# Expert tiles in two passes: the first 16 from the counts of six router rounds, the last round among tiles 4 to 10

## The chip, the core and the metric

The kernel runs on one core of one Trainium2 chip, as one program. Its five engines each have their own instruction queue and work it off strictly in order: TensorE (PE, whose weight loads the profile lists as PEld), VectorE (DVE), ScalarE (ACT), GpSimd (POOL) and SyncE (SP), which only issues transfers. They wait for each other through semaphores alone. The metric is the device time of one execution in microseconds (us).

## The reference

The reference is one pre-norm decoder layer on x of 16 x 256 x 128 floats. Each sub-layer's output is added to x:

```
x = x + attention(layernorm(x))                 # windowed, compressed and selected parts, 8 heads
x = x + cross_attention(layernorm(x), context)  # 16 heads of 8, 64 context rows before the 256 own ones
x = x + moe(layernorm(x))

# moe
probs = softmax(x @ Wg + bg)                    # 8 experts
top   = top_k(probs, 2)                         # the other six get weight 0, the two are normalised
out   = sum over the two: weight * (gelu(x @ W1[e] + b1[e]) @ W2[e] + b2[e])   # 128 -> 512 -> 128
```

There are 4096 rows, so 8192 pairs of a row and an expert.

## The kernel before

Self-attention runs first, then cross attention, then the expert stage. All of x stays in on-chip memory as 32 tiles of 128 rows (`x_all`).

**Cross attention** works on 16 batches of two tiles each, two batches to a round of the loop (`pe_round`, `dve_round`, `act_round`, loop variable i). A batch has 16 heads h. At every head each engine issues the steps that the code lists for that h, so the queues are written out by hand. TensorE computes scores two heads at a time (`pe_both`), VectorE takes their maxima (`dve_max`, L764 and L765) and writes the shifts (`dve_shift`), TensorE transposes these (`pe_shift`, L782), ScalarE takes the exponential (L826), and TensorE multiplies by the values (L837). `tail` projects the result and adds it to x; VectorE's addition there (L893) signals `x_done`.

**The router** (class `Router`) takes 4 tiles a round, 8 rounds. A round goes through the engines in turn: VectorE's statistics (`stats_of`), GpSimd's reciprocal root (`pool_rstd`, L286) and normalisation (`normalise`, L159), TensorE's transposes (`pe_transposes`, L225), ScalarE's copy (`act_x32`, L261), TensorE's logits (`pe_logits`, L231), VectorE's shift (`shift`, L166 to L168), ScalarE's exponential (`act_exp`, L265), VectorE's two best experts (`pick_two`, L176 to L184), TensorE's ranks (`pe_ranks`: how many earlier pairs have gone to the same expert), VectorE's row numbers (`positions`, L191 to L197). From these GpSimd computes the gates (`pool_gates`, L294 to L298) and scatters the normalised rows, each with its number and its gate, into a table in HBM, `sorted_rows` (`pool_scatter`, L307: 8 indirect transfers a round). Each expert owns 4096 rows of that table. `macc` keeps the running counts of all rounds. Rounds 0 to 6 are set among the heads of the cross attention that follows their tiles: round i - 1 runs in loop round i. Round 7 (tiles 28 to 31) has nothing left to run beside; its steps stand behind the last batch on each queue.

**The tables.** When round 7 has its positions, `pe_counts` (L250) brings the final counts to every partition and `tables` (L200 to L218) computes, for each of 39 tiles of 256 rows, its expert (`tabE`) and its first row in `sorted_rows` (`tabR`). An expert has as many tiles as its rows fill, the last one padded; 39 is the most that can be needed, and tiles left over read a row of padding.

**The expert stage** (class `Experts`) works off the 39 tiles. Every engine first waits for the tables (L383, L414, L453, L484), and reads the numbers of eight tiles at a time into registers (`values`, L340). SyncE, after all scatters have landed (L485), loads a tile's rows into one of four buffers (L492). TensorE transposes them into PSUM bank 4 or 5 by turns (`pe_tile`, L354), ScalarE copies the high half in 16 bits (`act_high`, L402), VectorE the low half, the row numbers and the gates (`dve_low`, L430 to L432). TensorE's first products are 12 matmuls (`pe_first`, L366 to L368), ScalarE adds the bias and takes gelu for each of four columns (`act_gelu`, L409), TensorE's second products are 16 matmuls (`pe_second`, L378). VectorE adds the bias and multiplies by the gate (`dve_rows`, L444 and L447), and GpSimd scatters the result by row number to HBM (L478, two indirect transfers a tile), out of four buffers whose transfers VectorE waits for. On TensorE's queue the order is: transposes of tile t + 2, first products of t + 1, second products of t. At the end `combine` adds the two expert rows of each row to x and stores it.

PSUM has eight banks; in cross attention 4 to 7 are called O, Z, X and Y. The buffers of cross attention and of the router share memory with those of the expert stage.

## Time and profile before

| what | us |
|---|---|
| median of 3 runs | 1169.58 (1169.28 to 1175.8) |
| the profiled execution | 1170.67 |
| its span, first to last instruction | 1168.9 |

| engine | busy us | share of the span |
|---|---|---|
| TensorE matmuls | 981.7 | 84% |
| VectorE | 821.3 | 70% |
| ScalarE | 580.3 | 50% |
| GpSimd | 406.0 | 35% |

The times in the rows count from the first instruction of the profiled execution. The difference between its time and its span, 1.8 us, lies around the program. Busy shares are means over stages with different limits; the stages are read separately in the rows below. The granted clock is the clock that TensorE was given, as a share of 2.4 GHz; 0.50 is 1.2 GHz.

### The profile page before, as it was taken

The numbers are of one execution on the slowest core, as the hardware profiler recorded it, in microseconds if no ns is written. First come the engines' busy times: TensorE is split into PE (matmuls) and PEld (weight loads), VectorE is DVE, ScalarE is ACT, GpSimd is POOL, SyncE is SP. The second block draws the span as 40 slices with busy tenths as digits, with TensorE's granted clock in tenths as the row PEclk, the third lists the DMA queues.
The fourth block names the chain that finished last, engine by engine and source line by source line (L and its number), as shares of the span: only waits on it lengthen the run. The fifth ranks groups of instructions, "written<-read, shape, count | busy, mean of one in ns | idle before, by whom it ended". The sixth has DMA issues, their size and how long they took to land.

```text
span 1168.9 us, 33739 instructions
## 1 busy us (share of the span) xinstructions
PE 981.7 (84%) x13530; PEld 729.4 (62%) x13530; DVE 821.3 (70%) x2710; ACT 580.3 (50%) x1301; POOL 406.0 (35%) x530
## 2 busy tenths in 40 slices
PE   3799999999999999975888888888888883499991
PEld 1567777777777777753555555655555552399991
DVE  6699999999999999753567677777677762244444
ACT  1355555555555555431456556655556561255550
POOL 7533333333333322103112244343425325355562
PEclk9999999999999999995899899999899996699996
DMA  5000000000000009998000000000000000222216
GB/s 128 1 4 9 2 11 2 11 3 11 2 11 2 11 2 206 177 177 134 1 2 2 7 16 18 4 20 2 20 2 20 13 9 19 57 76 77 81 56 216
DMA packets 61240, 47.46 MB, mean 41 GB/s; under 512 B 6317, under 2 KB 55376, under 8 KB 60576
## 3 DMA queue, kind: packets, MB, share of 16 engines
q1 hardware_dynamic: 56496, 36.71, 15.9%
q0 software_dynamic: 4592, 8.60, 2.2%
q8 instruction: 110, 1.80, 0.7%
q14 instruction: 42, 0.34, 0.1%
HBM read 17.57 MB, written 28.64 MB: 40 GB/s over the span
## 4 chain that ended last, share of the span: by engine, by line
PE 53%; DVE 30%; ACT 6%; issue 5%; POOL 3%; DMA 2%; SPq 1%; POOLq 0%; DVEq 0%; ACTq 0%
PE ps L378 6%; PE ps L754 4%; PE ps L1708 3%; DVE x_mneg L765 3%; PE ps L837 3%; PE ps L804 3%; PE ps L666 3%; PE ps L1689 2%; PE ps L748 2%; DVE x_mneg L764 2%; DVE a_mixm L1770 2%; ACT x_E L826 2%; PE ps L1453 2%; PE ps L1720 2%; DVE a_mneg L1645 2%
## 5 line engine op out<-in xcount | busy, mean ns | idle before, releaser
L826 ACT ACTIVATE x_E<-ps 128x512 f32<-128x512 f32 x256 | 152.5, 612 | 97.0 <-PE ps L804 97.0
L764 DVE TENSOR_REDUCE x_mneg<-ps 128x2 f32<-128x384 f32 x128 | 71.3, 557 | 89.4 <-PE ps L748 89.0
L754 PE MATMUL ps<-x_QM,x_KT 32*128 32x256 f16 (+2 forms) x768 | 101.3, 238 | 30.2 <-ACT x_E L826 20.0
L1697 ACT ACTIVATE a_E<-ps 128x512 f32<-128x512 f32 x128 | 77.8, 608 | 56.0 <-PE ps L1689 56.0
L765 DVE TENSOR_REDUCE x_mneg<-ps 128x2 f32<-128x640 f32 x128 | 104.1, 814 | 0.0
L478 POOL DMA_INDIRECT expert_rows<-f_ost,f_idu x78 | 76.8, 984 | 66.1 <-DVE f_ost L447 53.0
L1599 POOL TENSOR_TENSOR a_rope<-a_qraw,rope_sb 128x144 f32<-128x144 f32 x32 | 15.7, 491 | 237.3 <-ACT a_sq L1545 237.3
L754 PEld LDWEIGHTS ps<-x_QM,x_KT 32*128 32x128 f16 x768 | 53.2, 93 | 67.5 <-ACT x_E L826 26.3
L1727 ACT COPY a_OT<-ps 128x448 f32<-128x448 f32 x65 | 34.6, 532 | 116.9 <-PE ps L1708 116.9
L1112 POOL TENSOR_TENSOR x_rstd<-x_ve,minus_half 128x2 f32<-128x2 f32 x16 | 11.5, 720 | 213.4 <-DVE x_ve L622 213.4
L1689 PE MATMUL ps<-a_QT,a_KT 128*128 128x64 f16 (+2 forms) x1280 | 79.6, 210 | 0.0
L378 PE MATMUL ps<-W2f,f_h 128*128 x624 | 75.9, 275 | 0.0
L804 PE MATMUL ps<-maskk_x,identB 128*128 128x64 bf16 (+1 forms) x768 | 74.6, 207 | 0.0
L837 PE MATMUL ps<-x_E,x_V 128*10 128x256 f32 (+2 forms) x1560 | 72.8, 322 | 0.5 <-ACT x_E L826 0.5
L378 PEld LDWEIGHTS ps<-W2f,f_h 128*128 128x128 f32 x624 | 72.7, 192 | 0.4
L1708 PE MATMUL ps<-a_E,a_V 128*64 128x64 f32 (+2 forms) x1300 | 72.4, 258 | 0.1
L307 POOL DMA_INDIRECT sorted_rows<-r_rows,r_posu x64 | 62.7, 980 | 20.7 <-issue 20.7
L1689 PEld LDWEIGHTS ps<-a_QT,a_KT 128*128 128x128 f16 x1280 | 67.4, 99 | 0.0
L444 DVE TENSOR_TENSOR f_o<-ps,b_all 128x256 f32<-128x256 f32 x39 | 16.6, 424 | 72.0 <-issue 62.2
L409 ACT ACTIVATE f_h<-ps,b_sb 128x256 f32<-128x256 f32 x156 | 61.5, 476 | 5.6 <-PE ps L368 1.5
L1606 POOL TENSOR_TENSOR a_rq<-a_ms,minus_half 128x16 f32<-128x16 f32 (+1 forms) x32 | 57.4, 1812 | 4.2 <-DVE a_ms L1351 2.7
L837 PEld LDWEIGHTS ps<-x_E,x_V 128*10 128x10 f32 x1560 | 37.9, 94 | 30.5 <-issue 5.3
(361 smaller groups left out, 2738.7 us busy)
## 6 DMA issues: line engine op xcount, KB each, us to landing
sorted_rows<-pad_row SPq DMA_DIRECT2D x8, 2080.0 KB, 32.8
f_xs<-sorted_rows SPq DMA_DIRECT2D x39, 130.0 KB, 2.2
f_y<-expert_rows SPq DMA_DIRECT2D x4, 1024.0 KB, 7.0
ffn_raw<-in_L_ffn_W_dram SPq DMA_DIRECT2D x8, 256.0 KB, 2.7
out_dram<-f_y SPq DMA_DIRECT2D x8, 256.0 KB, 5.2
expert_rows<-f_ost,f_idu POOLq DMA_INDIRECT x78
sorted_rows<-r_rows,r_posu POOLq DMA_INDIRECT x64, 2.4
ctx_all<-in_ctx_dram SPq DMA_DIRECT2D x1, 512.0 KB, 6.5
```

The costliest lines, as they stand in the source:

```text
L307: pool.indirect_dma_start(self.k.xs_dram[:, :], bass.IndirectOffsetOnAxis(ap=self.posu[:, w, i:i + 1], axis=0), self.rows[:, i, w, :], Non ...
L378: last = pe.matmul(k.ps[:, 6 + g, s * P:(s + 1) * P], self.h32[:, g, c, s * P:(s + 1) * P], w2, start=(c == 0 and s == 0), stop=(c == self ...
L478: pool.indirect_dma_start(k.y_dram[:, :], bass.IndirectOffsetOnAxis(ap=self.idu[:, t % (2 * self.OBUF), s:s + 1], axis=0), self.ost[:, b, ...
L754: pe.matmul(out, weights, moving, start=start, stop=False, skip_group_check=True)
L764: dve.tensor_reduce(m[:, :, 0], S[:, :, 0:192], AX.X, ALU.max, negate=True)
L765: dve.tensor_reduce(m[:, :, 1], S[:, :, 192:512], AX.X, ALU.max, negate=True)\
L804: last = pe.matmul(self.t_bank(h)[:, at:at + n], self.k.identB[:, :], self.k.maskk_x[:, m:m + n], start=False, stop=True, skip_group_check ...
L826: act.activation(self.E32[:, u % 2, h % 4, :], self.t_bank(h), ACT.Exp).then_inc(self.exp_done.sem, 1)
L837: last = pe.matmul(self.O[32 * j:32 * j + self.VW, (u % 2) * 256 + q0:(u % 2 + 1) * 256], self.V32[:, par, c, 4 * u + j, :], self.E32[:, u ...
L1689: last = pe.matmul(T[:, at:at + n], self.KT[:, par, part, k0:k0 + P], self.QT[:, par, h, q0:q0 + n], start=False, stop=(part == 0), skip_g ...
L1697: act.activation(self.E32[:, h, :], self.t_bank(h), ACT.Exp).then_inc(self.exp_done.sem, 1)
L1708: last = pe.matmul(self.O[D * j:D * j + D, w * 256 + q0:w * 256 + q0 + n], self.V32[:, par, o, :], self.E32[:, 2 * p + j, at:at + n], star ...
```

## The change

The expert stage runs in two passes over one loop of 39 tiles.

- *Early counts.* When rounds 0 to 5 have their positions, the counts so far are brought to all partitions (TensorE, in batch 14 at head 5, PSUM bank Z; TensorE then waits until VectorE has taken them). At head 7 of that batch VectorE computes `tables_early`: an expert gives as many tiles as its rows fill completely (`is_ge`, 15 steps), and the first 16 of these become tiles 0 to 15. Six rounds are 6144 pairs, 24 tiles' worth, and eight experts leave less than eight of them in remainders, so there are at least 16.
- *Final tables.* Behind round 7, `tables` takes from each expert's tiles those already given (`done`) and fills tiles 16 to 38.
- *Waits.* Each engine waits for the early tables at tile 0 and for the final ones at tile 16. SyncE waits for the scatters of six rounds at tile 0, for all at tile 16. TensorE waits for the last addition of cross attention before tile 0.
- *Round 7 among the tiles.* Statistics, root and normalisation stay where they were. On TensorE the transposes stand behind the second products of tile 4, the logits behind tile 5, ranks behind tile 7, counts behind tile 8. On ScalarE the row copy and the copy of the transposes stand behind the gelus of tile 5 (loop step 4), the exponential behind those of tile 6. On VectorE shift, picks, positions and tables stand behind the rows of tiles 5, 6, 7 and 8. On GpSimd the gates stand ahead of the scatters of tile 6, and two of round 7's scatters ahead of those of tiles 7, 8, 9 and 10 each.
- *Banks.* Round 7 uses bank 5 (Z) throughout; so all tiles are transposed into bank 4, and a tile's transposes wait until VectorE has read the tile before.
- *Memory.* The buffers of the router and of cross attention no longer share memory with those of the expert stage. A few semaphores are merged to stay within their number; who waits for what there is the same.

The diff, without the merged semaphores:

```diff
+    EARLY_ROUNDS, EARLY_TILES = 6, 16
...
+    def counts(self, dve, bank, which):
+
+        dve.wait_ge(self.counts_ps, which + 1)
+        self.table_st.done(dve.tensor_tensor(self.red[:, :], bank[:, 64:64 + self.E], self.k.first_row[:, :],
+                                             ALU.subtract))
+
+    def inclusive(self, dve):
+        k, E, st = self.k, self.E, self.table_st
+        st.done(dve.tensor_tensor(self.p1[:, :, :], k.upto[:, :, :], bc(self.nt[:, :], 1, E), ALU.mult))
+        st.done(dve.tensor_reduce(self.incl[:, :], self.p1[:, :, :], AX.X, ALU.add))
+
+    def owners(self, dve, n, weights):
+
+        k, E, st = self.k, self.E, self.table_st
+        cmp, cm2, et, exl = self.cmp[:, 0:n, :], self.cm2[:, 0:n, :], self.et[:, 0:n], self.exl[:, 0:n]
+        st.done(dve.tensor_tensor(cmp, bc(k.iota_nt[:, 0:n], 2, E), bc(self.incl[:, :], 1, n), ALU.is_ge))
+        dve.tensor_reduce(et, cmp, AX.X, ALU.add)
+        st.done(dve.tensor_tensor(cm2, cmp, bc(weights, 1, n), ALU.mult))
+        dve.tensor_reduce(exl, cm2, AX.X, ALU.add)
+        st.done(dve.scalar_tensor_tensor(self.r1[:, 0:n], et, float(self.CAP // self.SLOTS), k.iota_nt[:, 0:n],
+                                         ALU.mult, ALU.add))
+        st.done(dve.tensor_tensor(self.r2[:, 0:n], self.r1[:, 0:n], exl, ALU.subtract))
+
+    def tables_early(self, dve, bank):
+
+        k, E, n, st = self.k, self.E, self.EARLY_TILES, self.table_st
+        c1 = self.c1[:, :, 1:16]
+        st.done(dve.tensor_tensor(c1, bc(self.red[:, :], 2, 15), bc(k.slot_steps[:, 1:16], 1, E), ALU.is_ge))
+        st.done(dve.tensor_reduce(self.nt[:, :], c1, AX.X, ALU.add))
+        self.inclusive(dve)
+        st.done(dve.tensor_tensor(self.exc[:, :], self.incl[:, :], self.nt[:, :], ALU.subtract))
+        st.done(dve.tensor_scalar(self.exc[:, :], self.exc[:, :], float(n), None, ALU.min))
+        st.done(dve.scalar_tensor_tensor(self.done[:, 0:E], self.incl[:, :], float(n), self.exc[:, :], ALU.min,
+                                         ALU.subtract))
+        dve.tensor_tensor(self.dd[:, :], self.done[:, 1:E + 1], self.done[:, 0:E], ALU.subtract)
+        self.owners(dve, n, self.nt[:, :])
+        dve.tensor_scalar(self.tabR[:, 0:n], self.r2[:, 0:n], float(E * self.CAP // self.SLOTS), float(self.SLOTS),
+                          ALU.min, ALU.mult)
+        dve.tensor_scalar(self.tabE[:, 0:n], self.et[:, 0:n], float(E - 1), None, ALU.min).then_inc(self.early_tables, 1)
+
     def tables(self, dve, bank):
 
-        k, E, NT, st = self.k, self.E, self.NT, Steps(dve, self.table_step)
-        dve.wait_ge(self.rank_ps.sem, self.rounds + 1)
-        st.done(dve.tensor_tensor(self.red[:, :], bank[:, 64:64 + E], k.first_row[:, :], ALU.subtract))
+        k, E, n, st = self.k, self.E, self.NT - self.EARLY_TILES, self.table_st
+        at = slice(self.EARLY_TILES, self.NT)
+        self.counts(dve, bank, 1)
         st.done(dve.tensor_tensor(self.c1[:, :, :], bc(self.red[:, :], 2, 16), bc(k.slot_steps[:, :], 1, E), ALU.is_gt))
         st.done(dve.tensor_reduce(self.nt[:, :], self.c1[:, :, :], AX.X, ALU.add))
...
+        st.done(dve.tensor_tensor(self.nt[:, :], self.nt[:, :], self.done[:, 0:E], ALU.subtract))
+        self.inclusive(dve)
+        st.done(dve.tensor_tensor(self.exc[:, :], self.nt[:, :], self.dd[:, :], ALU.subtract))
+        self.owners(dve, n, self.exc[:, :])
+        st.done(dve.tensor_tensor(self.r1[:, 0:n], self.r2[:, 0:n], self.done[:, 0:1].broadcast_to([P, n]), ALU.add))
+        dve.tensor_scalar(self.tabR[:, at], self.r1[:, 0:n], float(E * self.CAP // self.SLOTS), float(self.SLOTS),
                           ALU.min, ALU.mult)
-        dve.tensor_scalar(self.tabE[:, :], self.et[:, :], float(E - 1), None, ALU.min).then_inc(self.pos_ready.sem, 1)
...
-    def pe_counts(self, pe, bank):
-        pe.wait_ge(self.pos_ready.sem, self.rounds)
+    def pe_counts(self, pe, bank, rounds):
+        pe.wait_ge(self.pos_ready.sem, rounds)
         pe.matmul(bank[:, 64:64 + self.E], self.k.all_ones[:, :], self.macc[:, :], start=True, stop=True)\
-            .then_inc(self.rank_ps.sem, 1)
+            .then_inc(self.counts_ps, 1)
...
-    def pool_scatter(self, pool, n):
-        pool.wait_ge(self.rows_ready.sem, self.rows_ready.value(n, 1))
-        pool.wait_ge(self.pos_ready.sem, self.pos_ready.value(n, 1))
-        pool.tensor_tensor(self.nop[:, 1, :, :], self.nop[:, 0, :, :], self.nop[:, 0, :, :], ALU.add)
-        for i in range(self.T):
+    def pool_scatter(self, pool, n, tiles=range(4)):
+        if tiles[0] == 0:
+            pool.wait_ge(self.rows_ready.sem, self.rows_ready.value(n, 1))
+            pool.wait_ge(self.pos_ready.sem, self.pos_ready.value(n, 1))
+            pool.tensor_tensor(self.nop[:, 1, :, :], self.nop[:, 0, :, :], self.nop[:, 0, :, :], ALU.add)
+        for i in tiles:
...
-    def values(self, engine, table, t):
+    def values(self, eng, engine, table, t):
+        r = self.k.router
+        if t == 0:
+            eng.wait_ge(r.early_tables, 1)
+        if t == r.EARLY_TILES:
+            eng.wait_ge(r.pos_ready.sem, r.rounds + 1)
...
-        if t >= 2:
-            pe.wait_ge(self.xlo_ready, t - 1)
+        if t >= 1:
+            pe.wait_ge(self.xlo_ready, t)
         for s in range(2):
-            last = pe.transpose(self.k.ps[:, 4 + t % 2, s * P:(s + 1) * P], self.xs[:, t % self.XBUF, s, 2:],
+            last = pe.transpose(self.k.ps[:, 4, s * P:(s + 1) * P], self.xs[:, t % self.XBUF, s, 2:],
                                 self.k.identF[:, :])
...
     def tensor(self, pe):
-        pe.wait_ge(self.k.router.pos_ready.sem, self.k.router.rounds + 1)
+        r, n = self.k.router, self.k.router.rounds - 1
+        pe.wait_ge(self.k.cross.x_done.sem, self.k.cross.x_done.value(self.k.B, 1))
         e = []
         for t in range(-1, self.NT):
             if (t + 1) % 8 == 0 and t + 1 < self.NT:
-                e += self.values(mybir.EngineType.PE, self.k.router.tabE, t + 1)
+                e += self.values(pe, mybir.EngineType.PE, r.tabE, t + 1)
             if t < 0:
                 self.pe_tile(pe, 0)
             self.pe_tile(pe, t + 2)
                 self.pe_first(pe, t + 1, e[t + 1])
             if t >= 0:
                 self.pe_second(pe, t, e[t])
+            if t == 4:
+                r.pe_transposes(pe, n, self.k.cross.Z)
+            if t == 5:
+                r.pe_logits(pe, n, self.k.cross.Z)
+            if t == 7:
+                r.pe_ranks(pe, n, self.k.cross.Z)
+            if t == 8:
+                r.pe_counts(pe, self.k.cross.Z, r.rounds)
...
     def scalar(self, act):
-        act.wait_ge(self.k.router.pos_ready.sem, self.k.router.rounds + 1)
+        r, n = self.k.router, self.k.router.rounds - 1
         e = []
         for t in range(-1, self.NT):
             if (t + 1) % 8 == 0 and t + 1 < self.NT:
-                e += self.values(mybir.EngineType.Activation, self.k.router.tabE, t + 1)
+                e += self.values(act, mybir.EngineType.Activation, r.tabE, t + 1)
             if t < 0:
                 self.act_high(act, 0)
             self.act_high(act, t + 2)
             if t + 1 < self.NT:
                 self.act_gelu(act, t + 1, e[t + 1])
+            if t == 4:
+                r.act_rows(act, n)
+                r.act_x32(act, n, self.k.cross.Z)
+            if t == 5:
+                r.act_exp(act, n)
...
     def vector(self, dve):
         st = Steps(dve, self.step)
+        r, n = self.k.router, self.k.router.rounds - 1
         e = []
-        dve.wait_ge(self.k.router.pos_ready.sem, self.k.router.rounds + 1)
         for t in range(-2, self.NT):
             if t >= 0 and t % 8 == 0:
-                e += self.values(mybir.EngineType.DVE, self.k.router.tabE, t)
+                e += self.values(dve, mybir.EngineType.DVE, r.tabE, t)
             self.dve_low(dve, t + 2)
             if t >= 0:
                 self.dve_rows(dve, st, t, e[t])
+            if t == 5:
+                r.shift(dve, n, self.k.cross.Z)
+            if t == 6:
+                r.pick_two(dve, n)
+            if t == 7:
+                r.positions(dve, n, self.k.cross.Z)
+            if t == 8:
+                r.tables(dve, self.k.cross.Z)
         self.combine(dve, st)
...
     def gpsimd(self, pool):
-        k = self.k
+        k, r, n = self.k, self.k.router, self.k.router.rounds - 1
         for t in range(self.NT):
             b = t % self.OBUF
+            if t == 6:
+                r.pool_gates(pool, n)
+            if t in (7, 8, 9, 10):
+                r.pool_scatter(pool, n, range(t - 7, t - 6))
             pool.wait_ge(self.o_ready, t + 1)
...
     def sync(self, sp):
         k, n = self.k, 4
-        sp.wait_ge(self.k.router.pos_ready.sem, self.k.router.rounds + 1)
-        sp.wait_ge(k.router.scattered, 16 * 2 * k.tiles + 16)
+        r = k.router
         row = []
         for t in range(self.NT):
             if t % 8 == 0:
-                row += self.values(mybir.EngineType.SP, self.k.router.tabR, t)
+                row += self.values(sp, mybir.EngineType.SP, r.tabR, t)
+            if t == 0:
+                sp.wait_ge(r.scattered, 16 * 2 * r.T * r.EARLY_ROUNDS + 16)
+            if t == r.EARLY_TILES:
+                sp.wait_ge(r.scattered, 16 * 2 * k.tiles + 16)
             if t >= self.XBUF:
...
-        r.pe_transposes(pe, r.rounds - 1, self.Z)
-        r.pe_logits(pe, r.rounds - 1, self.Z)
-        r.pe_ranks(pe, r.rounds - 1, self.X)
-        r.pe_counts(pe, self.X)
...
                         if h == 5:
                             pe.wait_ge(self.at_ready.sem, self.at_ready.value(b - 1, 2))
+                            if i == r.EARLY_ROUNDS + 1 and par == 0:
+                                r.pe_counts(pe, self.Z, r.EARLY_ROUNDS)
+                                pe.wait_ge(r.table_step.sem, 1)
...
-        r.dve_st = Steps(dve, r.steps)
+        r.dve_st, r.table_st = Steps(dve, r.steps), Steps(dve, r.table_step)
...
-        r.shift(dve, n, self.Z)
-        r.pick_two(dve, n)
-        r.positions(dve, n, self.X)
-        r.tables(dve, self.X)
...
+                if i == r.EARLY_ROUNDS + 1 and par == 0:
+                    if h == 5:
+                        r.counts(dve, self.Z, 0)
+                    if h == 7:
+                        r.tables_early(dve, self.Z)
...
-        r = self.k.router
-        r.act_rows(act, r.rounds - 1)
-        r.act_x32(act, r.rounds - 1, self.Z)
-        r.act_exp(act, r.rounds - 1)
...
-        r.pool_gates(pool, n)
-        r.pool_scatter(pool, n)
...
-        with ExitStack() as self.scope:
-            self.cross.alloc()
-            self.router.alloc()
         self.scope = ctx
+        self.router.alloc()
+        self.cross.alloc()
```

## Rows read from the trace of the kernel before

**Rows 1.** Windows: stretch, length, busy us (instructions) of PE, PEld, DVE, ACT, POOL, granted clock.

```profile
935.00:974.20 39.20, 32.24 (x485) 21.79 (x485) 24.58 (x88) 21.64 (x39) 12.02 (x18) 1.00 0.04 12
...
974.20:1010.10 35.90, 3.58 (x22) 2.91 (x22) 7.82 (x48) 1.44 (x3) 19.12 (x25) 0.52 0.11 32
...
1030.00:1139.70 109.70, 109.70 (x996) 105.18 (x994) 46.15 (x199) 64.28 (x167) 64.93 (x66) 1.00 0.26 72
```

**Rows 2.** Chain of waits, from round 6's last scatter on: start, us, what.

```profile
981.83 1.04 POOL r_rstd L286
...
986.23 1.13 PE ps L225 x4
...
995.50 1.10 POOL sorted_rows L307
...
1004.58 2.27 DMA sorted_rows<-r_rows,r_posu
...
1006.92 0.72 SPq L341
...
1007.83 2.23 DMA f_xs<-sorted_rows
...
1010.11 0.70 PE ps L354 x2
...
1017.30 1.79 PE ps L378 x16
...
1063.71 1.79 PE ps L378 x16
```

**Rows 3.** Timeline of VectorE and ScalarE: start, us, engine, line, operation, out<-in, count.

```profile
973.70 0.42 DVE L893 TENSOR_TENSOR x_all<-x_all,ps 128x256 f32<-128x256 f32 x1 [1.25 <-PE ps L886]
...
1012.95 1.28 ACT L409 ACT_TABLE_LOAD   x1 [1.06 <-PE ps L368]
...
1014.25 1.57 ACT L409 ACTIVATE f_h<-ps,b_sb 128x256 f32<-128x256 f32 x4
...
1019.70 0.48 DVE L447 TENSOR_SCALAR f_ost<-f_o,f_gate 128x128 f32<-128x128 f32 x2
```

**Rows 4.** Timeline of TensorE: tile 16's transposes.

```profile
1062.02 0.38 PE L354 MATMUL ps<-identF,f_xs 128*128 128x128 f32 x2
```

**Rows 5.** Timeline: steps of a router round (round 6's logits, then round 7).

```profile
961.75 1.06 PE L231 MATMUL ps<-Wg_sb,r_x 128*128 128x8 f32 x8
...
989.94 0.19 DVE L166 TENSOR_TENSOR r_lg<-ps,bg_sb 128x32 f32<-128x32 f32 x1 [14.55 <-PE ps L231]
...
992.37 0.29 DVE L184 TENSOR_TENSOR r_m<-iota,r_topf 128x32 bf16<-128x32 f32 x2
...
993.91 0.17 DVE L197 CAST r_posu<-r_posf 128x8 uint32<-128x8 f32 x1
...
998.09 0.17 DVE L218 TENSOR_SCALAR r_tabE<-r_et 128x39 int32<-128x39 f32 x1
```

**Rows 6.** Timeline of batch 14, heads 6 to 9.

```profile
937.67 0.81 DVE L765 TENSOR_REDUCE x_mneg<-ps 128x2 f32<-128x640 f32 x1
...
939.67 0.56 DVE L764 TENSOR_REDUCE x_mneg<-ps 128x2 f32<-128x384 f32 x1 [1.19 <-PE ps L748]
...
941.53 0.28 PE L782 MATMUL ps<-ident,x_QS 128*128 128x128 f16 x2
```

**Rows 7.** Windows: TensorE's clock where it falls and rises.

```profile
974.00:976.00 2.00, 0.00 (x0) 0.00 (x0) 1.28 (x10) 0.00 (x0) 1.48 (x2) 0.94 0.20 67
...
1016.00:1017.00 1.00, 1.00 (x8) 0.75 (x6) 0.56 (x3) 0.86 (x3) 0.00 (x0) 0.65 0.00 0
...
1143.00:1145.00 2.00, 0.31 (x3) 0.12 (x2) 1.06 (x3) 0.00 (x0) 1.19 (x2) 1.00 0.01 0
...
1145.00:1150.00 5.00, 0.00 (x0) 0.00 (x0) 0.00 (x0) 0.00 (x0) 2.75 (x3) 0.64 0.02 2
```

**Rows 8.** Page, costliest groups: line, engine, operation, count, busy us, mean ns, idle before.

```profile
L478 POOL DMA_INDIRECT expert_rows<-f_ost,f_idu x78 | 76.8, 984 | 66.1 <-DVE f_ost L447 53.0
```

More of the change, by code:

```diff
@@ L130, in alloc @@
         self.c1, self.nt, self.p1, self.incl = f("c1", [E, 16]), f("nt", [E]), f("p1", [E, E]), f("incl", [E])
+        self.done, self.dd, self.exc = f("done", [E + 1]), f("dd", [E]), f("exc", [E])
         self.cmp, self.cm2 = f("cmp", [NT, E]), f("cm2", [NT, E])
@@ L206, in tables @@
         st.done(dve.tensor_reduce(self.nt[:, :], self.c1[:, :, :], AX.X, ALU.add))
-        st.done(dve.tensor_tensor(self.p1[:, :, :], k.upto[:, :, :], bc(self.nt[:, :], 1, E), ALU.mult))
-        st.done(dve.tensor_reduce(self.incl[:, :], self.p1[:, :, :], AX.X, ALU.add))
-        st.done(dve.tensor_tensor(self.cmp[:, :, :], bc(k.iota_nt[:, 0:NT], 2, E), bc(self.incl[:, :], 1, NT), ALU.is_ge))
-        dve.tensor_reduce(self.et[:, :], self.cmp[:, :, :], AX.X, ALU.add)
-        st.done(dve.tensor_tensor(self.cm2[:, :, :], self.cmp[:, :, :], bc(self.nt[:, :], 1, NT), ALU.mult))
@@ L212, in tables @@
-        dve.tensor_reduce(self.exl[:, :], self.cm2[:, :, :], AX.X, ALU.add)
-        st.done(dve.scalar_tensor_tensor(self.r1[:, :], self.et[:, :], float(self.CAP // self.SLOTS), k.iota_nt[:, 0:NT],
-                                         ALU.mult, ALU.add))
-        st.done(dve.tensor_tensor(self.r2[:, :], self.r1[:, :], self.exl[:, :], ALU.subtract))
-        dve.tensor_scalar(self.tabR[:, :], self.r2[:, :], float(E * self.CAP // self.SLOTS), float(self.SLOTS),
+        st.done(dve.tensor_tensor(self.nt[:, :], self.nt[:, :], self.done[:, 0:E], ALU.subtract))
@@ L275, in pool_first @@
         pool.memset(self.nop[:, :, :, :], 0.0)
+        pool.memset(self.done[:, :], 1000.0)
         k.pool_st.done(pool.tensor_copy(self.macc[:, :], k.first_mean[:, :]))
@@ L2518, in tensor_setup @@
         n = self.E * self.C
-        pe.transpose(self.ps[:, 7, 0:n], self.b1_raw[:, :], self.identF[0:n, 0:n]).then_inc(self.b1T_ready, 1)
-        pe.wait_ge(self.self_ready, 1)
+        pe.transpose(self.ps[:, 7, 0:n], self.b1_raw[:, :], self.identF[0:n, 0:n]).then_inc(self.self_ps, 1)
+        pe.wait_ge(self.weights_split, 1)
         pe.wait_ge(self.cleared, 1)
```

18 lines of the change are left out of this document (9 added, 9 removed).

## The prediction

> **What bounds the kernel now.** I read four views in turn. The stretches first [rows 1]: cross attention keeps TensorE 82% busy (32.24 of 39.20 us), the expert stage from 1030 on keeps it 100% busy at the 2.4 GHz level, and between them lie 35.9 us in which TensorE works 3.58 us. Then the chain of waits through that hole [rows 2]: round 7, the last, goes through one engine after another. GpSimd can take its reciprocal root only at 981.83, after round 6's scatters; round 7's own eight scatters start at 995.50 and land at 1004.58 + 2.27 = 1006.85; SyncE loads the table values (0.72 us), the first row load takes 2.23 us, and tile 0's transposes start at 1010.11. The hole begins when the last residual add ends, at 973.70 + 0.42 = 974.12 [rows 3]. In the expert stage the second products start at 1017.30 for tile 0 and at 1063.71 for tile 14 [rows 2]: 46.41 / 14 = 3.315 us a tile, all of it TensorE, while VectorE, ScalarE and GpSimd are busy 42%, 59% and 59% [rows 1]. So whatever is set beside the tiles costs nothing unless it makes TensorE wait or work.
>
> **The change, part by part.** I follow one landmark, the transposes of tile 16, which start at 1062.02 now [rows 4]. From there on both kernels run 23 equal tiles and the same end, so its shift is the shift of the whole.
>
> *Early counts in cross attention.* At head 5 of batch 14 TensorE issues one small matmul, VectorE's subtraction follows, and TensorE waits for it: some 0.6 us. In round 7 this pair and the 13 operations of the tables behind it lie between the end of the positions, 993.91 + 0.17 = 994.08, and the last table write, 998.26 [rows 5]: 4.2 us. At head 7 VectorE runs 16 such operations; 15 slots and 16 tiles in place of 39 make the wide ones narrower, a few small ones come on, and I estimate 3.8 us from those rows. The max of head 6 ends at 937.67 + 0.81 = 938.48 and the next starts at 939.67 [rows 6], so 1.2 us of the 3.8 falls into idle time and 2.6 does not. Behind it stand that max, the shift, and the transposes that TensorE starts at 941.53 [rows 6]; TensorE waits for them in order. Cost 0.6 + 2.6 = 3.2 us, between 0.5 (the rest of the batch swallows it) and 4.6 (nothing is covered). I take 3.2, since in this stretch the chain passes back and forth between the two engines. The last add moves from 974.12 to **977.3**.
>
> *Start of the tiles.* The early tables and the first four row loads ask only for round 5, whose scatters GpSimd has behind it before round 6 begins. TensorE waits for the last add, loads eight expert numbers (0.72 us, as on SyncE [rows 2]) and transposes at 978.05. From tile 0's transposes to its second product took 7.2 us, nearly all of it at 1.2 GHz [rows 2, 7]. At 2.4 GHz: to the table load 1012.95 - 1010.11 = 2.84 [rows 2, 3], less half of the 1.4 that TensorE has in it (0.70 of transposes, about as much for the first column); then load and four gelus 2.9 [rows 3]; then a last column 0.4. That is 5.5 us, with ends 3.9 (TensorE's work alone, halved) and 7.2 (nothing gained). Tile 0's second product starts at **983.6**.
>
> *The single transpose bank* costs nothing: a tile's transposes now wait for the low half of the tile before, and so do the first products right behind them. If VectorE is late, both are.
>
> *Round 7 among the tiles.* GpSimd's normalisation ends where its transposes start, 986.23 [rows 2], or 989.4 with the shift, and tile 4's second product runs from 983.6 + 4 x 3.315 = 996.9 to 998.7: no wait. Four transposes behind it take 0.5 us (half of 1.13 [rows 2]), the logits behind tile 5 take 1.0 [rows 5]. Tile 6's second product starts at 996.9 + 2 x 3.315 + 1.5 = 1005.0 and ends at 1006.8; VectorE's rows of that tile end 1.1 us later (1019.70 + 0.48 against 1017.30 + 1.79 [rows 2, 3]), at 1007.9, and only behind them come the two picks. Shift, exp and picks took 992.66 - 989.94 = 2.7 us together [rows 5], some 1.8 of it the picks, so these end at **1009.7**. The exp stands on ScalarE with a table load ahead of it (1.28 [rows 3]) and is done by some 1005.8, 2 us before VectorE asks. The load that brings gelu back delays tile 7 by 1.1 us; ranks and counts add 0.4; the late tables (4.1 us on VectorE, by the same rows) stand ahead of tile 11's low half and hold tile 12's transposes by some 2.3 us.
>
> *GpSimd's queue sets tile 16.* Its order is gates, tile 6, two scatters, tile 7, two, tile 8, two, tile 9, two; SyncE loads tile 16 only when all have landed. From the end of the picks to the first scatter's issue: 995.50 - 992.66 = 2.84 [rows 2, 5]. Four tiles of two issues each: the scatters' pitch is (1004.58 - 995.50) / 7 = 1.30 [rows 2], an expert issue is as long (0.984 [rows 8] and 0.3 behind it), so 4 x 2.6 = 10.4. Eight scatters from first issue to landing: 1006.85 - 995.50 = 11.35. Then 0.3 for SyncE and 2.23 for the load. 1009.7 + 2.84 + 10.4 + 11.35 + 2.5 = **1036.8**. TensorE ends tile 13 at 1005.0 + 7 x 3.315 + 1.1 + 0.4 + 2.3 + 1.8 = 1033.8 and waits 3.0 us. Tiles 17 to 19 load right behind tile 16. The three small delays of the part before fall into this wait: were they zero, it would be longer by as much.
>
> *The sum.* Tile 16 moves from 1062.02 to 1036.8: 25.2 us. The profiled execution took 1170.67 (its span is 1168.9), so 1145.5; the median of the runs shown, 1169.58, is 1.1 lower, so **1144.4**.
>
> **The clock.** In the wait before tile 16 I take it as staying up. It fell at 975.8, 2.1 us after a sparse stretch's last matmul (mean 0.94 of 974 to 976), and at 1146.4, 3.1 us after dense work that ended at 1143.3 (0.31 busy from 1143; 0.64 of 1145 to 1150) [rows 7]. The 3.0 us come after dense work, so the second is the nearer row, by a hair. A fall costs at most 3.3 us: now the clock rose at 1016.7 (0.65 of that microsecond [rows 7]), after 6.6 us of work at half rate. The Trainium skill (TensorE: Matmul & The Clock Gate, section HAM oscillation) has bursts parted by DMA waits of this kind begin again at the low clock. By it the sum is 1147.7, which is the first rival.
>
> **Rivals.**
> 1. *The clock falls*, in the wait before tile 16 (+3.3), or in the thin start (tile 0's second product at 985.3, +1.7), or in both: 1146 to 1149.5. For it: the wait is only 0.1 us shorter than the one at the end. Against: it is a wait of one tile, with full work on either side.
> 2. *GpSimd is slower beside VectorE.* The first scatter, issued while the tables ran, took 1.10 [rows 2], an expert issue 0.984 [rows 8]. At 1.10 each, the 16 issues between picks and tile 16 add 1.9; at 1.33 they add 5.6: 1146 to 1150, and with the first rival 1153. The Trainium skill (GPSIMD Engine Reference, the table at its head) has GpSimd share its SBUF interfaces with VectorE. Little of it shows in 0.984 beside a VectorE 42% busy.
> 3. *No wait at tile 16*, because GpSimd gets to the scatters sooner: 3.0 us less, 1141.4; with the early tables swallowed too, 1138.7. Against: 16 issues in a row stand in that path.
> 4. *The start doesn't move*: some wait still holds tile 0 behind round 7. The hole stays, and the price of the early tables is added or swallowed: 1170 to 1173. I find no such wait in the order of the queues, but all five were rewritten.
> 5. *Slower.* TensorE runs the early tiles at 1.2 GHz, because the steps set among them break its work up. Such a tile costs 3.3 us more. From (25.2 + 11.7) / 3.315 = 11 such tiles on the kernel is over 1% slower; all 16 give 1144.4 + 53 = 1197. Against: from 1010.11 to 1016.7 the clock rose although a table load stood in the way, and then it stood at 1.00 [rows 1].
>
> **How the numbers follow.** The forecast has 0.40 (its own range 1141 to 1147, by the bounds of the cross term); rivals 1 and 2 together 0.30, rival 3 0.14, rival 4 0.08, rival 5 0.04; 0.04 stays for mixtures from 1156 to 1165. The range 1138 to 1154 leaves out rivals 4 and 5 and the mixtures. One per cent is 11.7 us, about what a measurement tells from no change: faster is under 1157.9. Faster 0.86, within 0.08 (most of rival 4 and some mixtures), slower 0.06.
>
> **What would show it.** Right: the last add near 977; tile 0's transposes within 1 us of it; TensorE 100% busy from tile 0's second product but for short pauses, and one of 2 to 4 us before tile 16 that a scatter's landing and a row load end; two more table loads on ScalarE; GpSimd without idle time from tile 6 to tile 10. Wrong in a step: the last add still at 974, or beyond 979 (early tables); the picks more than 14 us behind the start of tile 4's second product (round 7 among the tiles); a pause before tile 16 of over 5 us (GpSimd's queue); a granted clock under 1.00 there (rival 1). The forecast as a whole is wrong if tile 0 still starts after 1000.

## The result, and the profile after

The changed kernel took **1150.87 us** (1149.31 to 1153.6, four executions), against 1172.69 for the kernel before on the same chip: a ratio on record of 0.984 with an interval of 0.981 to 0.987 (the two medians alone give 0.981), some 18 us or 1.6% less. The forecast was 1144.4; the change is faster, the range of 1138 to 1154 held the time, but 6.5 us of the gain are missing. The execution profiled is the slowest of the four (1153.6, span 1151.8). It can be set against the profiled execution of before step by step, since both traces count from their first instruction. All times and ratios here leave out one execution in a slower state (1186.6 us, in the first experiment).

The hole between cross attention and the tiles is gone. First the windows of the kernel after, with the columns of [rows 1]: the end of cross attention, the start of the tiles and the later tiles; then batch 14 around the early tables; then the wait before tile 16.

```profile
935.00:974.20 39.20, 33.98 (x445) 21.86 (x441) 26.11 (x85) 19.32 (x36) 8.76 (x11) 0.83 0.10 25
...
982.90:990.50 7.60, 5.45 (x32) 3.79 (x33) 2.65 (x18) 4.25 (x10) 4.59 (x6) 0.64 0.33 86
1030.00:1124.00 94.00, 90.22 (x804) 85.73 (x803) 37.29 (x159) 52.34 (x134) 58.87 (x61) 0.98 0.25 71
...
944.50:946.50 2.00, 0.00 (x0) 0.00 (x0) 1.90 (x7) 0.07 (x1) 0.00 (x0) 1.00 0.00 0
946.50:947.50 1.00, 0.94 (x16) 0.72 (x17) 0.29 (x2) 0.07 (x1) 0.00 (x0) 0.94 0.54 125
947.50:961.50 14.00, 13.39 (x140) 7.53 (x138) 8.33 (x26) 5.78 (x11) 4.34 (x6) 0.52 0.13 30
...
1042.00:1043.00 1.00, 0.00 (x0) 0.00 (x0) 0.00 (x0) 0.00 (x0) 0.69 (x2) 0.97 0.65 151
1043.00:1045.00 2.00, 1.53 (x7) 1.16 (x8) 0.41 (x3) 0.39 (x2) 1.53 (x2) 0.50 0.88 244
```

The window of cross attention, which stood at a granted clock of 1.00 before [rows 1], is at 0.83 now. The fourth to sixth rows say where: TensorE stands still for 2 us at 944.5, and as soon as it works again the clock falls to 0.5, the 1.2 GHz level, and stays there for 14 us in which TensorE is busy 96% (13.39 of 14.00). Another fall comes some 20 us earlier, ahead of the block (below).

The timeline of the kernel after, around that place (the first rows answer to [rows 6]):

```profile
941.34 0.27 DVE L230 TENSOR_TENSOR r_c<-r_red,slot_steps 128x120 f32<-128x120 f32 x1
...
944.70 0.17 DVE L241 TENSOR_SCALAR r_tabE<-r_et 128x16 int32<-128x16 f32 x1
944.77 0.55 DVE L839 TENSOR_REDUCE x_mneg<-ps 128x2 f32<-128x384 f32 x1
...
942.34 1.06 PE L912 MATMUL ps<-x_E,x_V 128*10 128x256 f32 x24
...
946.56 0.28 PE L857 MATMUL ps<-ident,x_QS 128*128 128x128 f16 x2 [2.09 <-DVE x_QS L850]
...
950.66 1.90 PE L912 MATMUL ps<-x_E,x_V 128*10 128x256 f32 x24
...
919.33 0.41 DVE L968 TENSOR_TENSOR x_all<-x_all,ps 128x256 f32<-128x256 f32 x1
...
982.45 0.42 DVE L968 TENSOR_TENSOR x_all<-x_all,ps 128x256 f32<-128x256 f32 x1 [1.63 <-PE ps L961]
```

Sixteen operations run from 941.34 to 944.87, 3.5 us; the max behind them starts at 944.77. TensorE's transposes wait 2.09 us for it, and the same 24 matmuls that took 1.06 us take 1.90 behind the wait. The last two rows are additions to x. The addition of one batch stands at head 10 of the next one, so the row at 919.33 lies inside batch 13, and the one at 982.45 is the last of all. What lies between them is called the last stretch here (batches 14 and 15 and the end of 13; the expectations call it batches 14 and 15); it takes 63.12 us. In the kernel before, the first addition and a max behind it are these rows. Below them stand, for the kernel after, a wait, the same max, and a window:

```profile
918.14 0.41 DVE L893 TENSOR_TENSOR x_all<-x_all,ps 128x256 f32<-128x256 f32 x1
...
925.71 0.81 DVE L765 TENSOR_REDUCE x_mneg<-ps 128x2 f32<-128x640 f32 x1
```

```profile
923.72 0.37 PE L857 MATMUL ps<-ident,x_QS 128*128 128x128 f16 x2 [1.79 <-DVE x_QS L850]
...
928.19 0.81 DVE L840 TENSOR_REDUCE x_mneg<-ps 128x2 f32<-128x640 f32 x1
...
924.00:926.00 2.00, 2.00 (x13) 1.46 (x12) 0.29 (x1) 0.00 (x0) 0.17 (x1) 0.50 0.04 8
```

The last addition of before stands at 973.70 [rows 3], so its last stretch takes 55.56 us. It grew by **7.56 us**, where the forecast had 3.2. But 1.29 us of that come ahead of the block: the same max stands 8.86 us behind the first addition (928.19 - 919.33) instead of 7.57 (925.71 - 918.14), because the clock was at 0.50 behind a wait of 1.79 us which the kernel before has as well, at 922.53, where its clock stayed at 1.00.

The chain of waits of the kernel after, from the last add to tile 16 (it answers to [rows 2, 4]):

```profile
982.45 0.43 DVE x_all L968
982.88 0.86 issue
983.75 0.67 PE ps L400 x2
...
990.48 1.85 PE ps L424 x16
...
1011.72 1.79 PE ps L424 x16
...
1038.75 2.28 DMA sorted_rows<-r_rows,r_posu
...
1041.18 2.24 DMA f_xs<-sorted_rows
...
1043.47 0.69 PE ps L400 x2
```

Tile 0's transposes come 0.88 us behind the last add, and tile 16's wait for the last scatter and the row load, as foreseen. They move from 1062.02 to 1043.47, 18.55 us; the span shrinks by 17.1, since tile 16 starts at 1.2 GHz (the window 1043 to 1045).

### The profile page after: what moved, and what is told of

The parts are those of the page before. It is cut to its first block, busy times and chain, and to the rows that moved or that the text cites. A ratio compares the mean times of both kernels' runs of the same rounds, so it can differ in the third digit from the quotient of the medians.

```text
span 1151.8 us, 33768 instructions
## 1 busy us (share of the span) xinstructions
PE 986.0 (86%) x13531; PEld 731.9 (64%) x13531; DVE 824.8 (72%) x2730; ACT 582.2 (51%) x1303; POOL 404.2 (35%) x531
## 4 chain that ended last, share of the span: by engine, by line
PE 53%; DVE 31%; ACT 7%; issue 5%; DMA 2%; POOL 1%; SPq 1%; POOLq 0%; DVEq 0%; ACTq 0%
PE ps L424 5%; PE ps L829 5%; PE ps L1777 4%; PE ps L912 4%; DVE x_mneg L840 3%; PE ps L879 3%; PE ps L741 3%; PE ps L1758 2%; PE ps L823 2%; DVE x_mneg L839 2%; DVE a_mixm L1839 2%; ACT x_E L901 2%; PE ps L1789 2%; DVE a_mneg L1714 2%; PE ps L1522 2%
```

## The experiments

"Before" was run with each; ratios to it are given with their interval. The direct price of a block of VectorE operations is what it adds to a stretch with the clock at 2.4 GHz.

**One block, alone.** Round 7 goes back behind cross attention as before; the early counts and tables stay.

```diff
+        r.pe_transposes(pe, n, self.k.cross.Z)
+        r.pe_logits(pe, n, self.k.cross.Z)
...
         for t in range(-1, self.NT):
...
-            if t == 4:
-                r.pe_transposes(pe, n, self.k.cross.Z)
-            if t == 5:
-                r.pe_logits(pe, n, self.k.cross.Z)
...
```

> Round 7 stands behind cross attention again, on every queue, and all engines wait for its tables before tile 0; early counts and early tables stay in batch 14. So the expert stage starts as in the kernel before, and what is left over against it is the price of the early tables in cross attention. In the changed kernel's trace TensorE waits 2.09 us behind them at head 9, the clock then falls to 1.2 GHz for 14 us, and the last add comes 8.75 us later than before. Theory (the wait costs the clock as well): 5 to 8 us over the kernel before, a granted clock under 1.00 in batch 14 behind the tables. Rival 1 (direct price only, 3.2 us as forecast; the rest of the 8.75 is scatter between runs): 2 to 4 us over it. Rival 2 (the loss is in the expert stage): 0 to 1 us over it.

1172.93 us, ratio 1.006 (1.003 to 1.009): by the ratio **7.0 us** slower than before (4 to 10). The last stretch goes from 914.59 to 976.48, 61.89 us, 6.33 over before. Here nothing falls ahead of the block (919 to 940 is at 1.00), and behind TensorE's wait of 2.09 us the clock is low from 941 to 955. The direct price alone (3.2) is out, if narrowly.

**Dummy matmuls in the wait.**

```diff
+                        if h == 9 and i == r.EARLY_ROUNDS + 1 and par == 0:
+                            for _ in range(36):
+                                pe.matmul(self.Z[:, 256:384], self.k.identB[:, :], self.k.maskq_x[:, :], ...)
```

> The changed kernel, but TensorE works off 36 matmuls of 128 columns (about 2 us) into an unused half of bank Z at head 9 of batch 14, where it otherwise waits for VectorE. The wait stays as long, only TensorE isn't idle in it. Theory (clock): no fall of the clock at that place, 3 to 5 us less than the changed kernel. Rival 1 (direct price): no change, within 1 us. Rival 2 (expert stage): no change.

1147.36 us, ratio 0.981 (0.978 to 0.984). In its trace the last stretch takes 58.83 us (916.44 to 975.27) and the clock stands at 1.00 from 939 to 948. The intervals of this and of the changed kernel overlap, so by itself it decides little. Its tiles show something else: tile 16 waits as long as in the changed kernel, and the clock stays up behind the wait (a row of the timeline and a window).

```profile
1037.22 0.44 PE L400 MATMUL ps<-identF,f_xs 128*128 128x128 f32 x2 [3.77 <-DMA f_xs<-sorted_rows]
...
1038.00:1040.00 2.00, 2.00 (x20) 1.92 (x19) 0.56 (x3) 1.63 (x5) 1.57 (x2) 1.00 0.45 137
```

**The block in four pieces.** Four operations each at heads 7 and 15 of batch 14, 7 and 12 of batch 15.

```diff
-                    if h == 7:
-                        r.tables_early(dve, self.Z)
+                if i == r.EARLY_ROUNDS + 1 and (par, h) in ((0, 7), (0, 15), (1, 7)):
+                    r.tables_early(dve, 4)
...
```

> The changed kernel, but the 16 operations of the early tables run in four groups of four, at heads 7 and 15 of batch 14 and heads 7 and 12 of batch 15, where the trace of before shows VectorE idle for about 1 us each. TensorE's wait of 2.09 us should go. Theory (clock): both parts of the price go, 5 to 7 us less than the changed kernel. Rival 1 (direct price only): 2 to 3 us less. Rival 2: no change within 1 us.

1144.84 us, ratio 0.979 (0.976 to 0.982): the forecast's time, by a kernel without the long wait.

**Round 7 two tiles earlier**, all its steps.

```diff
-            if t == 4:
+            if t == 2:
                 r.pe_transposes(pe, n, self.k.cross.Z)
...
```

> The changed kernel, but every step of round 7 among the tiles stands two tiles earlier (transposes behind tile 2, logits 3, picks 4, ranks and positions 5, counts and tables 6, gates ahead of tile 4, scatters with tiles 5 to 8). By the rates of the changed kernel's trace its scatters then land 6.6 us earlier, and TensorE's wait of 3.78 us before tile 16 goes, with the clock's fall behind it (1.4 us). Theory: 4 to 5 us less than the changed kernel, no fall of the clock near tile 16. Rival (given back later: GpSimd is the bound and VectorE waits for its buffers): 0 to 1 us less, with the wait at a later tile.

1155.47 us (1145.53 to 1156.44), ratio 0.987 (0.984 to 0.991): no gain in the median, a miss. The profiled execution is one at 1145.53, and shows that the edit did its part. TensorE's waits by cause from 985 to 1060 (in total, times, longest), the kernel after and then this one:

```profile
PE ps L400 <- DMA f_xs<-sorted_rows: 3.8, 1, 3.8
PE ps L400 <- DVE f_xlo L492: 3.5, 2, 2.3
```

```profile
PE ps L400 <- DVE f_xlo L492: 2.4, 1, 2.4
```

The wait before tile 16 is gone, and from the last add's end to the end of the span it is 166.1 us instead of 168.9. The other wait stays: the late tables hold tile 10 by 2.4 us, and 1016 to 1021 then has a clock of 0.66. Its timeline also has the block in batch 14 once without a fall right behind it:

```profile
918.46 0.41 DVE L968 TENSOR_TENSOR x_all<-x_all,ps 128x256 f32<-128x256 f32 x1
...
944.41 0.28 PE L857 MATMUL ps<-ident,x_QS 128*128 128x128 f16 x2 [0.95 <-DVE x_QS L850]
...
977.28 0.42 DVE L968 TENSOR_TENSOR x_all<-x_all,ps 128x256 f32<-128x256 f32 x1 [1.25 <-PE ps L961]
```

Here TensorE had just come through a short fall (938 to 942 at 0.57), reached the block later and waited only 0.95 us; 944 to 950 is at 1.00. The last stretch takes 58.82 us, **3.26 us** over before, and one more short fall lies in it (951.5 to 955.5 at 0.57). Up to the next addition, at 946.71, it is 28.25 us against 25.68 before (918.14 to 943.82): 2.57 us, the direct price, where the forecast had 3.2. The other 0.7 comes in the step with that fall.

**The change again, and dummies among the tiles.** Four kernels ran together.

> The changed kernel once more, unchanged, on the chip and in the rounds of the three runs beside it. If the 1150.9 us of the first comparison is a matter of what that kernel does, its ratio to the kernel before comes out at 0.983 to 0.986 again (about 1150 us where the kernel before takes 1168). If a good part of the early tables' price was a clock fall that happened to be in those few executions, the ratio is 0.979 to 0.981, level with the spread tables (0.9792).

1148.56 us (1141.94 to 1158.74), ratio 0.985 (0.982 to 0.989): the first result holds. Again a wait of 2.09 us, again a fall (0.52 from 939 to 960), and 64.62 us for the last stretch, 9.06 over before; 1.43 of them come ahead of the block again (the max at 920.55, 9.00 us behind the first addition), with the clock at 0.51 from 916 to 919.5.

The next adds, to the earlier round 7, 40 dummy matmuls ahead of tile 10; the one after, to the spread tables, 40 ahead of tile 12 and 64 ahead of tile 16.

```diff
+            if t + 2 == 10:
+                self.busy(pe, t, 40)
             self.pe_tile(pe, t + 2)
...
```

> The last round two tiles earlier, as in the run before (1145.5, 1146.7 and four at 1155.3 to 1156.4 us), and 40 matmuls of 128 columns that nobody reads in TensorE's wait of 2.4 us for the late tables, ahead of tile 10. Theory: the two groups are the clock behind that wait, which stays at 1.2 GHz for one length of time or for a longer one; with TensorE kept at work through the wait the group at 1155 goes, and all executions lie at 1143 to 1148 us. Rival: the groups come from another stretch (cross attention, the thin start of the tiles); then both groups are still there, and the median is at 1146 to 1156 us as chance has it.

1145.16 us (1137.5 to 1153.68), ratio 0.981 (0.978 to 0.985): still 16 us wide. The rival holds; the scatter is not from tile 10.

> The early tables in four groups of four, as in the run that took 1144.8 us, and dummy matmuls ahead of tile 12 (40, where TensorE waits 2.3 us for the late tables) and ahead of tile 16 (64, where it waits 3.8 us for the scattered rows). Theory: where the clock falls behind these waits it costs 1.4 us (the changed kernel's trace shows 2.8 us at half rate behind the second), so 1 to 2 us less than the spread tables alone, 1142.5 to 1144 us. Rival: the clock falls behind such waits in few executions only, and the dummies run past the end of the wait where it is short: no difference, or up to 1 us more.

1142.58 us, ratio 0.979 (0.977 to 0.981), no less than the spread tables alone. The trace has a clock of 1.00 from 1012 to 1042, so the falls behind these waits can be kept out, but the median doesn't show a gain.

> Three edits together: the early tables in four groups, the last round two tiles earlier with the 40 dummy matmuls ahead of tile 10, and TensorE's read of the first eight experts' numbers ahead of its wait for the last add (it took 0.86 us behind it). If the gains add up: 5.8 (spread) and 3.8 (no wait at tile 16) and 0.8 us less than the changed kernel, 1139 to 1142 us. Rival: the start two tiles earlier is paid back by TensorE, VectorE and GpSimd colliding in the tiles 5 to 10: 1143 us or more, no better than the spread tables alone.

**1137.69 us** (1137.14 to 1141.55), ratio 0.975 (0.973 to 0.977): the gains add up. This kernel beats the one before and the changed one.

**What is left.** Three more edits: the 36 dummies of batch 14 set into the earlier round 7 as well; the late tables in four pieces at tiles 6 to 9 in the kernel of the three edits; and there 24 dummies ahead of the wait for the last add.

> The last round two tiles earlier with the 40 matmuls ahead of tile 10 (its six executions went from 1137.5 to 1153.7 us), and now also the 36 matmuls in TensorE's wait behind the early tables in batch 14. One edit against that run, so it tells where its spread comes from. Theory: from the clock, which falls behind the 2.1 us wait for the early tables and stays down for 13 to 21 us, in some executions and not in others; with TensorE at work in that wait all executions lie within about 6 us, at 1137 to 1143 us, and batches 14 and 15 take 58.8 us in the trace (3.25 us more than in the kernel before, the direct price). Rival: the spread comes from the tiles or from the earlier batches; it stays 15 us wide around 1145 us.

1145.54 us (1135.94 to 1148.74), ratio 0.979 (0.976 to 0.983). The last stretch took 58.99 us in the trace, as expected (the dummies began late and ran 0.9 us past the wait), but the executions stay 13 us apart and the median did not move: in this kernel the rival holds.

> The kernel of the three edits without the dummy matmuls ahead of tile 10, and the late tables in four groups of three or four operations in the tiles 6 to 9 instead of one block of 3.8 us. Expected where the 2.3 us that tile 10 waits (or fills with dummies) are the whole price of that block: 2 to 2.5 us less than the run with the three edits (1137.7 us), 1135 to 1136 us. Rival: VectorE gives the wait back in smaller pieces, at the tiles 8 to 11, and GpSimd or the loads end last: within 1 us of it, or more.

> The same, with 24 dummy matmuls ahead of TensorE's wait for the last add. Theory: the thin start of the tiles runs at 1.2 GHz because TensorE has little to do around the last add; kept at work it starts at 2.4 GHz and gains 1 to 1.3 us, 1134 to 1135 us. Rival: the clock has fallen by then (the traces show the fall 0.5 to 1.5 us ahead of tile 0); then the dummies run at half rate for 2.6 us and make tile 0 late by up to 1.3 us, 1136 to 1138 us.

1139.46 us, ratio 0.974 (0.971 to 0.978), and 1137.95 us, ratio 0.974 (0.970 to 0.977). Neither differs measurably from the kernel of the three edits; the first falls to its rival (three shorter waits for VectorE among the tiles, 2.1 us together, are in the trace), the second can't be told. Its trace starts the tiles at a clock of 1.00 (968 to 976), where the one without has 0.76 (973 to 980).

**The block four times more.** This one puts the disputed cost where it can be counted.

```diff
+                if i in (3, 4, 5, 6) and par == 0 and h == 7:
+                    r.tables_early(dve, self.Z, False)
...
```

> The changed kernel, and the block of 16 VectorE operations of the early tables four times more, at head 7 of the batches 6, 8, 10 and 12, with results that nobody uses (the block in batch 14 writes the same tables again, from the right counts). This puts the disputed cost four times into one trace. Theory: each block costs 2.6 to 3.3 us directly, by a wait of TensorE of about 2 us, and the clock falls behind most of these waits and costs 3 to 6 us each time: 10.4 to 13.2 us directly and 10 to 20 us for the clock, 20 to 33 us in all, and the granted clock's dips follow the blocks in the trace. Rival: the fall behind the block of batch 14 was chance or is proper to that batch: 10 to 13 us in all, and no more dips in these batches than in the kernel before.

1180.57 us, ratio 1.008 (1.005 to 1.011). Against the changed kernel's 0.984 and 0.985 that is 27 to 28 us, **6.7 to 7 a block**. Its timeline has the four added waits, and its windows the clock around the first of them:

```profile
736.79 0.28 PE L859 MATMUL ps<-ident,x_QS 128*128 128x128 f16 x2 [3.37 <-DVE x_QS L852]
...
794.75 0.28 PE L859 MATMUL ps<-ident,x_QS 128*128 128x128 f16 x2 [3.37 <-DVE x_QS L852]
...
852.64 0.28 PE L859 MATMUL ps<-ident,x_QS 128*128 128x128 f16 x2 [3.37 <-DVE x_QS L852]
...
911.39 0.39 PE L859 MATMUL ps<-ident,x_QS 128*128 128x128 f16 x2 [3.38 <-DVE x_QS L852]
```

```profile
734.00:736.60 2.60, 0.00 (x0) 0.00 (x0) 2.46 (x9) 0.00 (x0) 0.57 (x1) 1.00 0.00 0
736.90:743.90 7.00, 7.00 (x68) 4.14 (x67) 4.16 (x11) 2.06 (x4) 0.00 (x0) 0.52 0.01 2
743.90:746.00 2.10, 2.10 (x26) 1.58 (x27) 1.50 (x11) 0.60 (x1) 0.64 (x1) 0.96 0.00 0
...
794.80:801.90 7.10, 7.10 (x69) 4.24 (x70) 4.26 (x11) 2.06 (x4) 0.00 (x0) 0.53 0.00 0
...
852.70:859.80 7.10, 7.10 (x69) 4.25 (x70) 4.32 (x11) 2.06 (x4) 0.00 (x0) 0.54 0.00 1
...
911.40:917.90 6.50, 6.50 (x55) 3.88 (x59) 3.36 (x8) 2.06 (x4) 0.00 (x0) 0.50 0.01 4
...
754.00:758.00 4.00, 3.75 (x44) 2.01 (x44) 2.45 (x8) 1.27 (x3) 0.00 (x0) 0.57 0.00 0
```

Four blocks, four waits, four falls, each right behind its wait and some 7 us long, with TensorE busy all the while. More falls follow each of them (the last row is one): from 730 to 955 the clock falls twelve times here, and twice in the kernel before. One thing was left open: does the fall come from TensorE's standing still, or from the block?

```diff
+                        if h == 9 and i in (3, 4, 5, 6, 7) and par == 0:
+                            for _ in range(36 if i == 7 else 56):
+                                pe.matmul(self.Z[:, 256:384], self.k.identB[:, :], self.k.maskq_x[:, :], ...)
...
```

> The five blocks of the run before (1180.6 us, 27.7 us more than the changed kernel by the ratios), and dummy matmuls of 128 columns in TensorE's wait behind each of them: 56 behind the blocks of the batches 6, 8, 10 and 12 (waits of 3.37 us), 36 behind that of batch 14 (2.09 us). VectorE's work stays what it was. Theory: the fall of the clock comes from TensorE standing still in that wait, and is most of what a block costs beyond its direct price; with the dummies the dips behind the blocks go, and 10 to 18 us come back, 1162 to 1170 us. Rival: the clock falls in these batches for another reason (VectorE's load, or TensorE's work behind the wait), and the dummies only fill time: within 3 us of 1180.

1160.59 us, ratio 0.994 (0.991 to 0.997): **17 us come back** (0.0145 of 1168), 3.4 for each of five blocks. The same places in its windows, and its timeline around the first block:

```profile
734.70:742.00 7.30, 6.85 (x96) 4.63 (x97) 5.67 (x21) 2.61 (x5) 0.56 (x1) 1.00 0.01 2
789.00:797.00 8.00, 7.30 (x104) 4.90 (x101) 6.19 (x24) 2.61 (x5) 0.62 (x1) 1.00 0.01 2
...
754.00:758.00 4.00, 4.00 (x66) 2.87 (x67) 2.86 (x10) 3.79 (x7) 0.58 (x1) 1.00 0.01 2
```

```profile
731.17 3.29 PE L1056 MATMUL ps<-maskq_x,identB 128*128 128x128 bf16 x56
734.71 0.29 PE L859 MATMUL ps<-ident,x_QS 128*128 128x128 f16 x2 [0.26 <-DVE x_QS L852]
...
707.79 0.41 DVE L970 TENSOR_TENSOR x_all<-x_all,ps 128x256 f32<-128x256 f32 x1
...
737.01 0.41 DVE L970 TENSOR_TENSOR x_all<-x_all,ps 128x256 f32<-128x256 f32 x1
...
762.72 0.41 DVE L970 TENSOR_TENSOR x_all<-x_all,ps 128x256 f32<-128x256 f32 x1
```

The clock stays at 1.00 behind the block, and from 730 to 955 it falls only once (823.5 to 830.5). From addition to addition it takes 29.22 us where a block lies between them and 25.71 in the next step, without one: a direct price of 3.51, and no more. In the trace without dummies two such steps with one block take 57.52 us (709.87 to 767.39) instead of 54.93 here, so there the clock costs 2.6 us a block; the medians say 3.4. So such a block costs 3.5 us by its length (2.6 in batch 14) and about as much again by the clock, and that second half comes from TensorE standing still behind it: VectorE's work is the same in both runs.

## Why the prediction was wrong

The forecast moved tile 16 by 25.2 us; the profiled span moved by 17.1. The 8.1 us between them, by the prediction's own steps:

| step | forecast | measured | short by |
|---|---|---|---|
| up to the addition in batch 13 | 0 | 919.33 - 918.14 | 1.19 |
| early counts in cross attention | 3.2 | 63.12 - 55.56 = 7.56 | 4.36 |
| last add's end to tile 16 | 59.5 | 1043.47 - 982.87 = 60.60 | 1.10 |
| behind tile 16's start | 0 | 18.55 - 17.1 | 1.45 |

- **Early counts in cross attention: the step that failed.** Its direct price was about right, 3.2 against 2.6. Its upper bound, 4.6, was not one: it counted only VectorE's microseconds. The block makes TensorE wait 2.09 us, the clock falls behind that wait and costs more than the block itself. Of the 7.56 us, 2.57 are the direct price, 1.29 come from the fall ahead of the block, and 3.7 remain for the clock behind it; it is 3.8 in the first experiment (6.33 - 2.57) and 5.1 where the change ran again (9.06 - 2.57 - 1.43). The prediction did ask whether the clock falls in the wait it saw coming before tile 16, and did not ask it of the wait that its own first step makes in batch 14. For tile 16 it took full work on either side as an argument against a fall; in batch 14 such work was no protection. Its estimate that a fall costs at most 3.3 us does not hold there either: the clock was low for 14 and 21 us.
- **A row of before would have told.** TensorE waits 1.79 us for VectorE at the same place of each of the batches 4, 6, 8, 10, 12 and 14, and in the trace of before the clock fell behind two of these six waits. One of them, with a window behind it:

```profile
817.16 0.27 PE L782 MATMUL ps<-ident,x_QS 128*128 128x128 f16 x2 [1.79 <-DVE x_QS L775]
...
820.00:822.00 2.00, 1.62 (x21) 1.15 (x20) 1.42 (x4) 0.94 (x2) 0.00 (x0) 0.50 0.00 0
```

- **Up to the addition in batch 13** both kernels do the same work; the clock fell in both executions there, at different places (0.62 from 818 to 821 before, 0.57 from 902 to 914 after). It is scatter, not the change.
- **Start of the tiles.** Tile 0's second product came 6.73 us behind its transposes, not 5.5: the clock (0.64 from 982.9 to 990.5) had fallen around the last add. Inside the bounds (3.9 to 7.2), by the first rival. Reading the numbers took 0.88 instead of 0.72.
- **Round 7 among the tiles** was right: from tile 0's second product to the end of the picks 25.87 us (forecast 26.1). The exponential's table load is at 1008.41, ahead of its data, and gelu's behind it delays tile 7 by next to nothing (1011.72 to 1015.07 is 3.35, a tile takes 3.315), where 1.1 was forecast; logits and transposes cost what was said.
- **GpSimd's queue sets tile 16**: 1016.35 to 1043.47, 27.1 us, as forecast to a tenth. The wait is 3.8 us instead of 3.0, mainly since the delay by gelu that was to fall into it did not come. Rival 2 (GpSimd slower) is out: the expert issues take 0.97 to 1.06 in the queue.
- **The clock**, taken as staying up in the wait before tile 16: it fell in this execution (1.45 us) and where the change ran again, and stayed up with the dummies of batch 14 (a wait of 3.77 us). The first rival, at a smaller price than its 3.3. The Trainium skill (TensorE: Matmul & The Clock Gate, section HAM oscillation) has bursts parted by DMA waits begin at the low clock. The rows before tile 16 of the kernel after agree, those of the run with the dummies do not; and the four added blocks show it for an engine's wait of 3.37 us inside work that keeps TensorE over 80% busy.
- **Rivals 3, 4 and 5** did not come: tile 16 waits, tile 0 starts at 983.75, the tiles run at 3.315.
- **The range** held the time, but not by this reasoning: rivals 1 and 2 had widened it, for falls and delays in the tiles, while most of what was missing came from batch 14. So far that is luck.

What stays open: single executions of the kernels with the whole block lie up to 17 us apart (1141.9 to 1158.7 for the changed kernel, 1168.6 to 1182.3 for the first experiment), those with the spread tables within 9. The clock has a part in it: with round 7 two tiles earlier, the two executions at 1145.5 and 1146.7 have a mean granted clock of 0.956 and 0.949, the four at 1155.3 to 1156.4 one of 0.928 to 0.943. Only profiled executions show where it fell, and every one of them has falls in cross attention that no block explains. In neither of the two kernels did the dummies of batch 14 alone move the median clear of the noise; what they are worth is shown by the five blocks.

## What to carry to other kernels

Price a block that is put ahead of TensorE's operands twice: by its length, and by the clock behind the wait that it makes, which here cost about as much again. Cut such a block into pieces that fit the idle time which is there (some 6 us came back, 0.984 and 0.985 against 0.979), or, where that can't be done, give TensorE matmuls that nobody reads to do in the wait (3.4 us a block). A step moved out of a hole has a price where it lands, and the landing place is to be read as closely as the hole: the waits that are already there, and what the clock did behind them.

## What the runs showed of the hardware

- In the waits of the blocks the granted clock is still 1.00 and is low when TensorE is at work again: 734.0 to 736.6 idle at 1.00, 736.9 to 743.9 busy throughout at 0.52. Such a fall is to be looked for behind the idle time; in the longer idle times of [rows 7] it came inside.
- Behind longer waits a fall came more often: in the cross attention of the fifteen traces one stands at the end of all eight waits of 2.09 us or more, and of 26 of the 90 waits of 1.79. The wait alone does not decide it: among the tiles the clock once stayed up behind a wait of 3.77 us.
- Work does not bring it back at once, nor after one fixed time: 7 us behind the four added blocks, 14 and 21 us behind the block of batch 14, with TensorE at 96% and 97% (20.39 of 21.00 us).
- A table load for ScalarE's exponential is taken as soon as its queue gets there, before the data (1008.41 against 1011.06), so half of a pair of loads lay in ScalarE's idle time.
